# Last expert split on VectorE, first gathers ahead of the attention scales, last two groups summed by halves

### What does this kernel compute?

```python
x = layernorm(x + attention(x))        # 16 heads of 64, windows of 128 and the one before
x = layernorm(x + mlstm(x, ctx, ctx))  # 4 heads of 64, gated decay matrix, norm per head
x = layernorm(x + ffn(x))

def ffn(flat):                          # 4096 tokens, E = 8 experts, top 2 of a softmax router
    w = top2(softmax(flat @ router.T + router_bias))
    gu = einsum('th,ehf->tef', flat, gate_up) + gate_up_bias
    gate, up = minimum(gu[..., :256], 7), clip(gu[..., 256:], -7, 7)
    act = (up + 1) * gate * sigmoid(1.702 * gate)
    down = einsum('tei,eih->teh', act, down_proj) + down_bias
    return einsum('teh,te->th', down, w)
```

### Which lines change?

Four edits:

- The low part of expert 7 is computed by VectorE at the end of slot 129, not by GpSimd in slot 128.
- In slot 129 GpSimd issues the first two gathers before the attention scales of the last group, not after them.
- VectorE splits the rows of steps 0 and 1 ahead of slot 130's moments and statistics, not at the slot's end.
- Groups 6 and 7 are summed behind all steps in halves of two sequences: loads of the pairs, adds, statistics, scales, normalization and store for each half. The moments and scales have two sets of buffers, so the moments of a group wait for the normalization of the group before the last.

```diff
@@ -68,7 +68,8 @@
 
 
 EXPERT_SLOTS = ((0, 66), (1, 82), (2, 113), (3, 117), (4, 120), (5, 124), (6, 125), (7, 128))
-VECTOR_EXPERT = 6
+VECTOR_EXPERTS = ((6, 125), (7, 129))
+POOL_EXPERTS = E - len(VECTOR_EXPERTS)
 FIRST_STEP_SLOT = 130
 SOURCE_SLOTS = ((0, SLOTS - 2), (1, ALL_SLOTS - 1))
 NAME_SLOTS = ((0, SLOTS + 1), (1, ALL_SLOTS - 1))
@@ -78,8 +79,8 @@
 LIST_STEP = FIRST_BLOCK[1] - 6
 FIRST_SUM = FIRST_BLOCK[1] + 5
 SUM_STEPS = [FIRST_SUM + 3 * g for g in range(PARTS[0][1])]
-SUM_STEPS += [NB + 2 + 3 * k for k in range(GROUPS - PARTS[0][1])]
-ALL_STEPS = SUM_STEPS[-1] + 5
+ALL_STEPS = NB + 2
+TAIL = PARTS[0][1]
 
 
 def part_of_group(j):
@@ -114,7 +115,12 @@
 
 def sums_at(i, piece):
 
-    return [g for g in range(GROUPS) if SUM_STEPS[g] + piece == i]
+    return [g for g in range(TAIL) if SUM_STEPS[g] + piece == i]
+
+
+def half_at(g, h):
+
+    return TAIL + 2 * (g - TAIL) + h
 
 
 def stand_apart(eng, passed):
@@ -313,9 +319,9 @@
         output_of = sb("output_of", [P, NB], I32)
         share_of = sb("share_of", [P, NB])
         e_stats = sb("e_stats", [P, GS, 6])
-        e_mv = sb("e_mv", [P, GS, 2])
-        e_rstd = sb("e_rstd", [P, GS])
-        e_shift = sb("e_shift", [P, GS])
+        e_mv = [sb(f"e_mv{k}", [P, GS, 2]) for k in range(2)]
+        e_rstd = [sb(f"e_rstd{k}", [P, GS]) for k in range(2)]
+        e_shift = [sb(f"e_shift{k}", [P, GS]) for k in range(2)]
 
         def x_buf(i):
             return big[:, (i % NX) * DM:(i % NX + 1) * DM]
@@ -362,6 +368,9 @@
         NY = 3
         first_sums = [grid(early, k * GS * DM, GS, DM) for k in range(NY)]
         other_sums = [[grid(early, (NY + 2 * k + c) * GS * DM, GS, DM) for c in range(2)] for k in range(NR)]
+
+        def half(h):
+            return slice(h * GS // 2, (h + 1) * GS // 2)
 
         def sums(g):
             return first_sums[g % NY], *other_sums[g % NR]
@@ -412,6 +421,7 @@
         pair_stored = [sem(f"pair_stored{k}") for k in range(2)]
         fetched = [sem(f"fetched{k}") for k in range(NX)]
         out_stored = [sem(f"out_stored{k}") for k in range(NV)]
+        half_loaded = [sem(f"half_loaded{k}") for k in range(NR)]
         r_loaded = [sem(f"r_loaded{k}") for k in range(NR)]
         y_stored = [sem(f"y_stored{k}") for k in range(NY)]
 
@@ -595,26 +605,42 @@
                     sp.dma_start(sums(g)[c], pair_out[c * TOKENS + g * GT:c * TOKENS + (g + 1) * GT, :]
                                  .rearrange("(s p) d -> p s d", p=P)).then_inc(r_loaded[g % NR], 16)
 
+            def load_half(g, h):
+                if g == TAIL and h == 0:
+                    for k in range(NV):
+                        sp.wait_ge(out_stored[k], out_stores(k, NB))
+                if h == 0:
+                    sp.wait_ge(y_stored[g % NY], 16 * (g // NY))
+                first = g * GT + h * GT // 2
+                for c in range(2):
+                    at_ = c * TOKENS + first
+                    sp.dma_start(sums(g)[c][:, half(h), :], pair_out[at_:at_ + GT // 2, :]
+                                 .rearrange("(s p) d -> p s d", p=P))\
+                        .then_inc(r_loaded[g % NR] if h == 0 else half_loaded[g % NR], 16)
+
+            def store_half(g, h):
+                sp.wait_ge(S["y_done"], GS * g + half(h).stop)
+                sp.dma_start(rows_of(out, g)[:, half(h), :], sums(g)[0][:, half(h), :])\
+                    .then_inc(y_stored[g % NY], 16)
+
             def store(g):
                 sp.wait_ge(S["y_done"], GS * (g + 1))
                 sp.dma_start(rows_of(out, g), sums(g)[0]).then_inc(y_stored[g % NY], 16)
 
-            late = PARTS[1][0]
-            for g in range(late + NR):
+            for g in range(GROUPS):
                 load_y2(g)
-                if g < late:
+                if g < TAIL:
                     load_pairs(g)
                 if g >= NR:
                     store(g - NR)
-            for g in range(late, late + NR):
-                load_pairs(g)
-            for g in range(late + NR, GROUPS):
-                load_y2(g)
-                load_pairs(g)
-            for g in range(late, GROUPS):
-                store(g)
+            for g in range(TAIL, GROUPS):
+                for h in range(2):
+                    load_half(g, h)
+            for g in range(TAIL, GROUPS):
+                for h in range(2):
+                    store_half(g, h)
             for k in range(NY):
-                sp.wait_ge(y_stored[k], 16 * len(range(k, GROUPS, NY)))
+                sp.wait_ge(y_stored[k], 16 * sum(1 + (g >= TAIL) for g in range(k, GROUPS, NY)))
         @block.gpsimd
         def _(pool):
             pool.memset(ident[:], 0.0).then_inc(S["consts"], 1)
@@ -787,8 +813,17 @@
 
             def output_scales(g):
                 pool.wait_ge(S["e_mv_ready"], GS * (g + 1))
-                root(pool, S["e_scale"], 4 * g, e_rstd[:], e_mv[:, :, 1], eps_all[:], minus_half[:])
-                norm_shift(pool, S["e_scale"], 4 * g + 2, e_shift[:], e_mv[:, :, 0], e_rstd[:], S["pool_passed"])
+                mv, rstd, shift = e_mv[g % 2], e_rstd[g % 2], e_shift[g % 2]
+                root(pool, S["e_scale"], 4 * g, rstd[:], mv[:, :, 1], eps_all[:], minus_half[:])
+                norm_shift(pool, S["e_scale"], 4 * g + 2, shift[:], mv[:, :, 0], rstd[:], S["pool_passed"])
+
+            def half_scales(g, h):
+                mine = half(h)
+                base = 4 * half_at(g, h)
+                pool.wait_ge(S["e_mv_ready"], GS * g + mine.stop)
+                mv, rstd, shift = e_mv[g % 2][:, mine, :], e_rstd[g % 2][:, mine], e_shift[g % 2][:, mine]
+                root(pool, S["e_scale"], base, rstd, mv[:, :, 1], eps_all[:, mine], minus_half[:, mine])
+                norm_shift(pool, S["e_scale"], base + 2, shift, mv[:, :, 0], rstd, S["pool_passed"])
 
             def slot(n):
                 g, u = divmod(n, UNITS)
@@ -797,11 +832,11 @@
                     add_bias(g)
                 if k in (9, 11, 13, 15) and is_group(j):
                     mask_decays(j, (k - 9) // 2)
-                if u == 1 and 1 <= g <= GROUPS:
-                    attention_scales(g - 1)
                 if n == FIRST_STEP_SLOT - 1:
                     for f in range(LEAD):
                         fetch(f)
+                if u == 1 and 1 <= g <= GROUPS:
+                    attention_scales(g - 1)
                 if n == FIRST_STEP_SLOT:
                     for f in range(LEAD, FETCH):
                         fetch(f)
@@ -824,12 +859,16 @@
                     if n == m:
                         load_lists(p)
                 for e, m in EXPERT_SLOTS:
-                    if n == m and e != VECTOR_EXPERT:
+                    if n == m and e < POOL_EXPERTS:
                         lower_expert(e)
                 for i in steps_after(n):
                     step(i)
                     for g in sums_at(i, 3):
                         output_scales(g)
+
+            for g in range(TAIL, GROUPS):
+                for h in range(2):
+                    half_scales(g, h)
 
         @block.scalar
         def _(act):
@@ -1032,8 +1071,15 @@
                 act.wait_ge(S["e_scale"], 4 * (g + 1))
                 r = sums(g)[0]
                 for s in range(GS):
-                    act.activation(r[:, s, :], r[:, s, :], ACT.Identity, bias=e_shift[:, s:s + 1],
-                                   scale=e_rstd[:, s:s + 1]).then_inc(S["y_done"], 1)
+                    act.activation(r[:, s, :], r[:, s, :], ACT.Identity, bias=e_shift[g % 2][:, s:s + 1],
+                                   scale=e_rstd[g % 2][:, s:s + 1]).then_inc(S["y_done"], 1)
+
+            def half_norm(g, h):
+                act.wait_ge(S["e_scale"], 4 * half_at(g, h) + 4)
+                r = sums(g)[0]
+                for s in range(GS)[half(h)]:
+                    act.activation(r[:, s, :], r[:, s, :], ACT.Identity, bias=e_shift[g % 2][:, s:s + 1],
+                                   scale=e_rstd[g % 2][:, s:s + 1]).then_inc(S["y_done"], 1)
 
             def steps(n):
                 for i in steps_after(n):
@@ -1076,6 +1122,10 @@
                 if not drains(n):
                     steps(n)
 
+            for g in range(TAIL, GROUPS):
+                for h in range(2):
+                    half_norm(g, h)
+
         @block.vector
         def _(dve):
             def raise_weights(q):
@@ -1502,10 +1552,32 @@
                     dve.bn_stats(e_stats[:, s, :], r[0][:, s, :]).then_inc(S["e_stats_ready"], 1)
                 dve.wait_ge(S["e_stats_ready"], GS * (g + 1))
                 stand_apart(dve, S["dve_passed"])
-                if g:
-                    dve.wait_ge(S["y_done"], GS * g)
+                if g >= 2:
+                    dve.wait_ge(S["y_done"], GS * (g - 1))
                 for s in range(GS):
-                    dve.bn_aggr(e_mv[:, s, :], e_stats[:, s, :]).then_inc(S["e_mv_ready"], 1)
+                    dve.bn_aggr(e_mv[g % 2][:, s, :], e_stats[:, s, :]).then_inc(S["e_mv_ready"], 1)
```

(40 more changed lines are left out.)

### What does the profiler show before the change?

One profiled execution on the slowest core, in us unless ns is written; L12 is line 12 of the kernel. 1 busy time (PEld: TensorE's weight loads), 2 busy tenths in 40 slices (PEclk: granted clock), 3 DMA queues, 4 the chain that ended last, 5 costly groups with the idle time before them and its releaser, 6 DMA issues.

```text
span 1170.8 us, 24166 instructions
## 1 busy us (share of the span) xinstructions
PE 1008.7 (86%) x7400; PEld 826.9 (71%) x7400; DVE 824.0 (70%) x3265; ACT 655.1 (56%) x2251; POOL 505.6 (43%) x640
## 2 busy tenths in 40 slices
PE   5999999999899999989999989865988895898870
PEld 3788887777787777777778777653776774687650
DVE  7667667768668777876876786784676756578772
ACT  2566765676576666667667667632633342343542
POOL 6300102513440650461343165356658855566762
PEclk9999999999899999999999999877898987899995
DMA  6001101120310311212021013121322123226664
GB/s 197 13 9 34 35 10 37 46 74 11 55 55 11 65 38 55 53 31 73 11 56 55 20 44 102 65 61 42 96 82 64 62 92 55 74 82 216 205 191 130
DMA packets 74275, 79.19 MB, mean 68 GB/s; under 512 B 23772, under 2 KB 62849, under 8 KB 74154
## 3 DMA queue, kind: packets, MB, share of 16 engines
q1 hardware_dynamic: 64458, 57.06, 17.0%
q0 software_dynamic: 9696, 20.61, 5.9%
HBM read 58.62 MB, written 19.02 MB: 66 GB/s over the span
## 4 chain that ended last, share of the span: by engine, by line
PE 51%; DVE 18%; POOL 13%; ACT 8%; issue 6%; DMA 3%; another core or an unknown queue 1%; DVEq 0%; ACTq 0%; POOLq 0%; SPq 0%
PE proj_bank L1672 11%; PE proj_bank L1684 5%; PE acc L1724 5%; PE prob_bank L1736 4%; PE score_bank L1698 4%; PE prob_bank L1708 4%; PE acc L1909 4%; POOL pair_table L737 2%; ACT big L868 2%; POOL pair_out L779 2%; DVE big L1161 2%; POOL big L774 2%; DMA big<-y_rows,token_of 1%; PE proj_bank L1934 1%; DVE big L1137 1%
## 5 line engine op out<-in xcount | busy, mean ns | idle before, releaser
L1672 PE MATMUL proj_bank<-wx 128*128 128x512 f32 x768 | 214.3, 415 | 15.0 <-ACT big L854 10.8
L868 ACT ACTIVATE big<-big,neg_max 128x128 f32<-128x128 f32 x512 | 198.5, 392 | 26.2 <-DVE neg_max L1141 25.9
L1672 PEld LDWEIGHTS proj_bank<-wx 128*128 128x128 f32 x768 | 136.0, 190 | 54.6 <-ACT big L854 14.6
L847 ACT ACTIVATE big<-proj_bank 128x512 f32<-128x512 f32 x128 | 76.2, 595 | 149.8 <-PE proj_bank L1672 148.7
L705 POOL TENSOR_SCALAR_AFFINE_SELECT early<-early 128x512 f32<-128x512 f32 x32 | 22.4, 698 | 283.4 <-ACT early L904 283.2
L1161 DVE COPY big<-prob_bank 128x512 f32<-128x512 f32 x128 | 88.0, 688 | 55.4 <-PE prob_bank L1708 51.6
L1137 DVE CUSTOM_DVE_ANT_0 big<-score_bank,mask 128x128 f32<-128x128 f32 x512 | 117.6, 284 | 3.6 <-remote 2.1
L1684 PE MATMUL proj_bank<-wx 128*128 128x256 f32 x726 | 112.2, 291 | 3.0 <-ACT big L847 3.0
L779 POOL DMA_INDIRECT pair_out<-big,output_of x78 | 81.8, 1048 | 67.2 <-ACT big L1018 58.1
L1708 PE MATMUL prob_bank<-ident,big 128*128 128x128 f32 x512 | 80.9, 282 | 25.2 <-DVE oT_lo L1097 23.6
L1684 PEld LDWEIGHTS proj_bank<-wx 128*128 128x128 f32 x726 | 95.4, 191 | 9.1 <-ACT big L847 3.4
(11 more groups left out here) (278 smaller groups left out, 2359.3 us busy)
## 6 DMA issues: line engine op xcount, KB each, us to landing
early<-maxima SPq DMA_DIRECT2D x32, 256.0 KB
early<-pair_out SPq DMA_DIRECT2D x16, 512.0 KB, 6.3
big<-in_x_dram SPq DMA_DIRECT2D x8, 512.0 KB
x_res<-in_x_dram SPq DMA_DIRECT2D x8, 512.0 KB, 3.4
x_res<-in_ctx_dram SPq DMA_DIRECT2D x8, 512.0 KB, 3.4
early<-in_ctx_dram SPq DMA_DIRECT2D x32, 128.0 KB, 2.8
y_rows<-early SPq DMA_DIRECT2D x8, 512.0 KB, 3.3
early<-y_rows SPq DMA_DIRECT2D x8, 512.0 KB, 5.4
```

Of the source, the lines that this page charges most:

```text
L868: act.activation(probs[:, k, h, :], probs[:, k, h, :], ACT.Exp, bias=neg_max[:, k, h:h + 1], scale=ATT_SCALE, accum_out=row_sum[:, k, h:h ...
L1672: last = pe.matmul(proj_bank[:], w[q][:, c, col:col + P], xT_[:, c, :], start=(k == 0), stop=(k == 3 * KC - 1))
```

### What were the times without the change?

| what | value |
|---|---|
| time, median of 3 | 1172.12 us (1166.09 to 1175.78) |
| profiled execution, its time / its span | 1172.84 us / 1170.8 us |
| busy: TensorE, VectorE, ScalarE, GpSimd | 86%, 70%, 56%, 43% |
| granted clock, 810 to 830 us | 0.83 |
| granted clock, 830 to 860 us; matmuls busy | 1.00; 29.45 us |
| granted clock, 900 to 940 us; matmuls busy | 0.97; 34.46 us |
| last scatter issued | 1142.51 us |
| loads of the last two groups' pairs, first issue | 1145.14 us |
| last normalization (four activations) starts, takes | 1164.30, 2.07 us |

### Faster or slower?

Change in run time: -0.83%.

The changed kernel takes 1162.2 us (median of 20 runs, 1159.12 to 1169.39) against 1173.2 us of the one before (20 runs). The ratio is 0.9917, with a 95% interval of 0.9901 to 0.9934: 9.7 us, or 0.8%, faster; the two medians are 11.0 us apart. Gains said to be by the ratio are worked out in this way. The profiled execution has a span of 1159.1 us.

What follows compares the result with a forecast made beforehand. The prediction took waits among GpSimd, VectorE and ScalarE at the handover and in the last two groups' sums as the limit: 4 us plus 4.5 us, 8.5 to 9 us off 1172, so 1163 us, range 1157 to 1169.

Steps and rivals of the forecast that it cites:

- two terms: Gains forecast at the handover from attention to the expert blocks, 4 us, and in the last two groups' sums, 4.5 us.
- The rows of the first steps hold ScalarE, and ScalarE holds GpSimd: Handover: first rows' split queued behind VectorE's 6.93 us wait; split at once, the first projection starts near 799, six microseconds early.
- The step to the mask: Handover: second step's rows wait for gathers behind head work, landing near 804; mask ready 4 to 4.5 us earlier, not six.
- The later chain passes it on: After the handover: most of the later chain runs through engines that pass the earlier mask on; 4 us taken.
- The feared way to a slower kernel: Matmuls in 830 to 860 and 900 to 940 clocked at 0.84, adding some 11 us; slower by over 1%: chance 0.05.
- The tail: the step that failed: Last two groups: last scale, normalization and store cover half as much, about 1 us each for the last two.
- the sum's other terms: Tail: first half there 1.9 us sooner, 2.3 us wait for ScalarE ended, some 1.5 us lost to GpSimd's extra work.
- The cost of the halves: Tail: GpSimd works four times instead of two, its power 2.03 us while VectorE adds; some 1.5 us lost.

### Why the prediction came out right in its total, and where its two terms missed

The forecast was 1163 us, 4 us from the handover and 4.5 us from the tail; measured were 1162.2 us and 9.7 us by the ratio, inside the range. The sign, the size and both places were right. The two terms were not: the handover gave 5.6 us in the profile and the tail 2.85, so the errors, 1.6 us too little and 1.65 too much, cancelled. That the total fitted so well is luck. The profile places 8.5 us; the rest of the 9.7 is not placed, and the interval of the gain is 7.7 to 11.6 us.

The main cause of the measured gain is the handover. With its three edits alone the kernel took 1163.53 us against 1170.04 (ratio 0.9944, interval 0.9923 to 0.9965), and with the tail's edit alone 1165.74 (0.9964, 0.9944 to 0.9983). The two intervals overlap, so it is the stretches that rank them: the tail's edit alone took 2.6 us out of the tail, while with the handover's edits alone the stretch from TensorE's last transposes of probabilities to GpSimd's mask fell from 32.8 us to 27.3. Within it the early split of the first rows carries most: with that edit the only one at the handover the stretch was 29.0 us, and with it alone put back in the changed kernel 31.1 instead of 27.2.

**The rows of the first steps hold ScalarE, and ScalarE holds GpSimd.** This was argued and holds. VectorE's split of the first rows stood behind statistics that waited for GpSimd's head work (its part of the mLSTM's norm per head); TensorE's next transposes waited for the split, ScalarE for the transposes, and GpSimd's mask 6.02 us for ScalarE. After the change that last wait is 2.43 us. The first projection was said to start about six microseconds early; against the end of attention it started 8.1 us earlier (17.4 us behind it instead of 25.5).

**The step to the mask.** It was said that the mask comes 4 to 4.5 us earlier and not six, since step 2's rows still wait for gathers behind the head work. That limit is real: ScalarE waits 5.71 us for them after the change. What was mis-sized is when these gathers go. GpSimd's head work was said to end about 1.2 us sooner; the third gather, which follows it and brings step 2's rows, went 2.06 us sooner against the end of attention. Every kernel with the early split had its mask 7.2 to 7.3 us behind that gather. The reason lies at the chain's start. The first gather was put at 791.6, on the ground that VectorE has the list only then. But VectorE's two conversions of the list had taken 1.20 and 1.19 us only because GpSimd's split was running: the first began at 788.98 and ended at 790.18, with GpSimd's first piece at 790.13, and the second ended with GpSimd's second. Without the split they take 0.18 us each, and the gather went at 788.76. With the split put back on GpSimd they took 1.21 and 1.19 us again. The Trainium skill, "SBUF — State Buffer", section "Who interferes with whom", states that VectorE in its two-port modes, which a tensor_scalar can enter, or with two inputs in SBUF against a GpSimd operation that reads SBUF, shares one port pair with GpSimd under an exclusive lock, and that the one which comes second "fully blocks". This trace agrees, by 0.18 against 1.20 us.

**Something was taken back.** VectorE's split now runs beside GpSimd's attention scales, whose power took 2.14 us instead of 1.05. This was not in the sum. It is part of why the move of the split is worth only 0.9 us, though it frees 3.6 us of GpSimd. With the split put back alone, the first gather went only 1.76 us later, since without the split GpSimd waits 4.34 us for ScalarE just ahead of it; the shorter power gave 1.1 us of that back, and the third gather went 0.85 us later. The lead of the two gathers is worth 1.0 us.

**The later chain passes it on.** The forecast took this as given for most of the gain. About three quarters arrived in the one pair that tests it. On one chip the changed kernel took 1155.87 us and the one with the rows' split put back 1158.76, 2.9 us apart, while the stretch before the mask differed by 3.95; the expert steps behind were 0.9 us shorter where they began later. With six executions each and ranges that overlap, the share is rough: on another chip the kernel with the rows' split put back took only 1.2 us more than the one with the last expert's split put back, whose stretch was 3.0 us shorter. The feared way to a slower kernel, a lower clock for denser matmuls after the handover, did not come: over the 327 us behind the mask the granted clock was 0.92, and 0.91 in the 329 us before the change; in the two dense stretches, for which a fall to 0.84 was priced, it was 1.00 and 0.96, against 1.00 and 0.97 before.

**The tail: the step that failed.** The sum took about 1 us each for a shorter last normalization and a shorter store, 2 us together. They do not set the end, and these 2 us did not come; the sum's other terms, 1.9 and 2.3 less 1.5, make 2.7, and 2.85 were measured. GpSimd's closing drain, an instruction at the end of its queue, starts with its last scale and takes 6.55 us, before and after, and the program ends 0.2 us behind it; the stores were through 2.8 us before it. With 2.97 us of writes added on GpSimd behind its last scale, for which nothing waits, the tail grew from 25.4 to 28.4 us. So the tail shortened by what GpSimd's last scale moved, 2.85 us: the first half arrived 1.8 us sooner (6.1 us from the first load's issue to the first add before, 4.3 after; 1.9 had been said), and the stretch from the first add to the drain fell by 1.0 (12.8 to 11.8).

**The cost of the halves, right in size and wrong in place.** About 1.5 us were to be lost because GpSimd works four times. GpSimd's power took 0.71 us on half the columns, and GpSimd began the last scale 0.3 us behind the last moments; the 1.5 us were lost on VectorE, which needed 9.8 us to the last moments instead of 8.3 without its wait (adds of 0.69 us for 512 columns, 1.22 for 1024). The end of the 2.3 us wait for ScalarE is what pays: with a second set of moments and scales but whole groups the tail was 26.0 us, against 28.2 without the second set and 25.4 in the changed kernel, with the halves.

Not settled: the kernel with whole groups and the second set took 1160.44 us, 4.6 above the changed one on the same chip, of which its tail shows 0.8 in the profiles. Of the 4.0 us between the two spans, 2.6 lie ahead of the handover, at a granted clock of 0.98 against 1.00, and what made that differ was not found.

### What carries over to other kernels?

At a handover between phases look for the instruction that stands in an in-order queue behind a wait it has no need of: here two small splits of 0.4 us, moved ahead of that wait, took 3.8 us out of the stretch, while moving 3.6 us of work to another engine took out 0.9. Read from the closing rows which queue ends the program before shortening a tail; if it is GpSimd's drain, only GpSimd's last work counts. Here a second set of small buffers alone took 2.2 us out of the tail, and the halves another 0.6 to 0.8. Before moving work between VectorE and GpSimd, look at what runs on the other one at its new place as well as at its old one.

### What did the runs show of the hardware?

- GpSimd's closing drain took 6.55 us in nearly all profiles (6557, 6550, 6558, 6548 ns), and 6.27 us behind the added writes. In the changed kernel VectorE's took 0.24 us and ScalarE's 1.12 us. From the end of GpSimd's last operation to the end of the drain it was 6.3 us before and after the change, and 6.5 behind the added writes.
- An int32 operation of VectorE on 128x55 took 0.18 us, and 1.2 us beside a GpSimd tensor operation. The other way, GpSimd's power on 128x4 took 1.05 us, 2.14 beside VectorE's split of an expert, and 2.03 beside its adds.
- GpSimd took 2.35 us to subtract 128x1024 where VectorE took 1.21 us.
